# A new order of stages in the first half of an 8-core graph, expert and slicing kernel

## The chip, the cores and the metric

The kernel runs on one Trainium2 chip, the same program on 8 cores, each with its own sixteen of 128 graphs. The metric is the device time of one execution in microseconds: that of the slowest core. Nothing is sent between the cores.

## The reference, cut to what matters

Four residual layers stand one behind the other, on `x` of 128 graphs with 64 nodes and 128 features:

```python
x = x + elu(softmax(where(adj > 0, e0, -9e15)) @ Wh)            # graph attention, layer 0
x = x + shared(ln(x)) + sum_e mask_e * expert_e(ln(x))          # 1 shared + 8 experts, gelu, top-2 router
x = x + gelu(softmax(where(adj > 0, leaky(e1), -1e20), axis=1) @ h)   # graph attention, layer 1
x = x + slicing(ln(x))                                          # softmax slices, a scan in both directions, projections
```

Each layer first normalises its input. Every expert, the shared one too, is `gelu(x @ W1 + b1) @ W2`, with 128 features, 512 hidden values and 128 outputs; all eight are computed for all rows, and the router's mask weights them. The slicing layer needs the product of two of its weights, `W_x` and `W_slice`, divided by a temperature: this is data of the weights alone.

## The kernel before, in words

A core has 1024 rows: 8 tiles of 128, in two groups of four tiles (512 rows). A name such as A14 is a stage of the first group, A14' the same stage of the second. Each of the five engines has its own function per stage, and an order written out by hand, the strings of `FIRST_ORDER` (line 86 on), says in which order it runs through them; `in_order` walks the string. `H-3` calls stage H with 3. Between the engines there are only semaphores. The second half has such strings of its own (`LAST_ORDER`), which stay as they are.

The stages that matter here:

- A0 to A2: statistics (VectorE, L141), moments (L148, L151), the root on GpSimd (A1, L417), the normalised rows `xh_a` (L157). A3: transposition to `hT_a` on TensorE (L564), copied by ScalarE (L659). A4: pair scores on TensorE (L173, L176) and on VectorE the mask `keep_a` from the adjacency (L781). A5: masked scores and row maxima (L165, L182, L184). E6: exponentials on ScalarE (L671). A6, A7, A8: the product Wh (L576), the transposed probabilities (L583), the attention product (L589), with ScalarE's copies L664 and L679. A7 on VectorE is a reciprocal (L790); A9 divides into `z_a` (L795) and takes the minimum `ez_a` (L798). A10 is its exponential (L685), A11 the elu and the residual (L802, L804), B11 and A12 the statistics of the second normalisation, with the root on GpSimd (L421), A13 the rows (L157), A14 the transposition (L596, copy L689), A15 the router logits (L603, copy L694) and on VectorE the split of the rows into `h2hi` and `h2lo` (L820, L822). A16, A17, R-0, R-1 rank the experts on VectorE (L841 to L871), with one exponential on ScalarE (L699). A18 and A19 transpose the mask and multiply it with the biases.
- W-e: the weights of expert e (0 is the shared one) are loaded by SyncE into one of two buffers `w_stage` (512 KB), cast to `w_hi` by VectorE (L876), and the rest `w_lo` is subtracted by GpSimd (L425). The load of W-e waits until `w_lo` of expert e-2 is done.
- H-e: the hidden layer of expert e on TensorE, 4 banks with three matmuls each (L524 to L526); ScalarE takes two gelus from each bank (L642, L643), VectorE subtracts `g_lo` (L-e, L743), which frees the bank for the next expert. Y-e: the second layer, 48 matmuls (L539 to L541). T-e: VectorE adds it to X (L752, L759).
- P0-0: GpSimd centres `W_x` (L481) once the six slicing loads (SyncE's K2) are there; TensorE multiplies it with `W_slice` (L625, L627) into a bank; VectorE divides (P1-0, P1-1, L906 to L913) into `weff`, later split (P1-2, P1-3). P1-4 is a minimum over `neg_a` (L927), P2 its exponential and sign. P3 splits a bias row in three. P4, P5, P6 cast and split the weights of the last layer (`wfx`, `inw`, `wo`): ScalarE the high part (L713, L717, L723, L726), GpSimd the low one (L488, L492, L497).
- Hot-n: n dummy matmuls of zeros into a bank that nobody reads (L612), to keep TensorE occupied.
- C0 to C12: the third layer. For the first group it runs between the experts of the second.
- Z0: GpSimd clears the 38 semaphores of the first stages.

An expert's second layer waits for the one before it to be added (`added`), and at the first one also for `weff`, since `weff`'s product lies in the same bank.

## Time and profile before

| what | value |
|---|---|
| runs | 325.55, 336.65, 324.06 us; median 325.55 |
| the profiled execution | 324.1 us |
| its span, slowest core (core 6) | 322.4 us |
| spans of the eight cores | 318.8 to 322.4 us |
| TensorE busy | 285.7 us (89%) |
| VectorE busy | 244.1 us (76%) |
| ScalarE busy | 204.0 us (63%) |
| GpSimd busy | 100.6 us (31%) |

Times in the rows are microseconds from the start of the span. In a row of a timeline stand start, duration, engine, line, operation, output and inputs, and how often; in brackets the idle time of the engine ahead of it, and what ended it. PE is TensorE, PEld its weight load, ACT ScalarE, DVE VectorE, POOL GpSimd, SPq the DMA issues of SyncE. PEclk is the granted clock of TensorE, 1.00 for 2.4 GHz and 0.50 for 1.2 GHz.

### The profile page before, as it was taken

What the parts mean: (1) busy time and instruction counts of PE and PEld (TensorE: products, weight loads), DVE (VectorE), ACT (ScalarE), POOL (GpSimd) and SP (SyncE); (2) the same over time, 40 slices, a digit from 0 to 9 for tenths busy, and PEclk for the clock granted to TensorE, in tenths of its full rate; (3) what the DMA queues carried; (4) which work ended last, traced back from release to release, by engine and by line L of the source; (5) the groups of instructions that cost most, each with busy time, mean ns of one, the idle gap of its engine ahead of it and who ended that gap; (6) DMA issues with size and microseconds to landing.
All of it is one profiled execution on the core that took longest, in us unless ns stands there. A gap on an engine that the chain in (4) does not pass through costs nothing.

```text
span 322.4 us, 7410 instructions; the slowest of 8 cores (318.8 to 322.4 us)
## 1 busy us (share of the span) xinstructions
PE 285.7 (89%) x2857; PEld 188.7 (59%) x2894; DVE 244.1 (76%) x624; ACT 204.0 (63%) x366; POOL 100.6 (31%) x113
## 2 busy tenths in 40 slices
PE   7778799889989999896576599989999999999996
PEld 3444385866766658674255365485555466666564
DVE  5385887889999684897998789984979984699520
ACT  1400999999999999995357385894246564322331
POOL 5340722427604004314213123132071214533210
PEclk9976999999999999999999999999999999999999
DMA  4993162030141000000000000000000000000000
GB/s 106 207 243 87 59 212 66 11 124 2 35 127 57 2 3 2 1 2 0 2 0 3 0 2 19 0 8 2 1 2 18 0 5 14 16 11 2 8 12 16
DMA packets 8618, 12.00 MB, mean 37 GB/s; under 512 B 3771, under 2 KB 5317, under 8 KB 8582
## 3 DMA queue, kind: packets, MB, share of 16 engines
q1 hardware_dynamic: 8582, 11.51, 13.1%
q8 instruction: 23, 0.38, 0.5%
q14 instruction: 13, 0.11, 0.1%
HBM read 10.62 MB, written 0.52 MB: 35 GB/s over the span
## 4 chain that ended last, share of the span: by engine, by line
PE 31%; DVE 12%; issue 5%; POOL 2%; ACT 1%; SPq 1%; DMA 1%; ACTq 0%; POOLq 0%; DVEq 0%
PE bank L1062 6%; PE bank L1063 6%; PE bank L1061 5%; PE bank L1242 2%; PE bank L1285 2%; PE bank L1299 2%; POOL swbd L1425 1%; PE bank L1222 1%; PE bank L1259 1%; PE bank L1191 1%; DVE cv L1555 1%; DVE U L1492 1%; DVE rowmax_d L1458 1%; SPq L1648 1%; PE bank L1126 1%
## 5 line engine op out<-in xcount | busy, mean ns | idle before, releaser
L743 DVE TENSOR_TENSOR g_lo<-bank,g_hi 128x512 bf16<-128x512 f32 x72 | 46.5, 682 | 9.4 <-ACT bank L643 9.0
L642 ACT ACTIVATE g_hi<-bank,b 128x512 bf16<-128x512 f32 x72 | 51.2, 711 | 1.7 <-PE bank L526 1.2
L539 PE MATMUL bank<-w_hi,g_hi 128*128 128x128 bf16 x288 | 49.1, 219 | 0.7 <-DVE g_lo L743 0.5
L643 ACT ACTIVATE bank<-bank,b 128x512 f32<-128x512 f32 x72 | 49.6, 689 | 0.0
L541 PE MATMUL bank<-w_hi,g_lo 128*128 128x128 bf16 x288 | 49.1, 219 | 0.0
L540 PE MATMUL bank<-w_lo,g_hi 128*128 128x128 bf16 x288 | 49.1, 219 | 0.0
L539 PEld LDWEIGHTS bank<-w_hi,g_hi 128*128 128x128 bf16 x288 | 28.2, 98 | 2.3 <-DVE g_lo L743 0.8
L525 PE MATMUL bank<-h2lo,w_hi 128*128 128x512 bf16 x71 | 26.9, 379 | 2.9 <-DVE g_lo L743 2.2
L540 PEld LDWEIGHTS bank<-w_lo,g_hi 128*128 128x128 bf16 x288 | 28.2, 98 | 1.2
L541 PEld LDWEIGHTS bank<-w_hi,g_lo 128*128 128x128 bf16 x288 | 28.2, 98 | 0.0
L425 POOL TENSOR_TENSOR w_lo<-w_stage,w_hi 128x1024 bf16<-128x1024 f32 x9 | 19.5, 2173 | 25.6 <-DVE w_hi L876 25.4
L526 PE MATMUL bank<-h2hi,w_lo 128*128 128x512 bf16 x71 | 26.9, 379 | 0.1
L1425 POOL TENSOR_TENSOR swbd<-em_d,rden_d 64x512 f32<-64x512 f32 x8 | 12.3, 1543 | 40.0 <-DVE rden_d L1472 40.0
L524 PE MATMUL bank<-h2hi,w_hi 128*128 128x512 bf16 x58 | 22.1, 381 | 1.0 <-DVE g_lo L743 0.8
L1434 POOL TENSOR_TENSOR xd<-xtok,fd 128x512 f32<-128x512 f32 x8 | 10.0, 1249 | 39.9 <-DVE attT_c L1602 39.9
L759 DVE SCALAR_TENSOR_TENSOR X<-bank,mask,X 128x128 f32<-128x128 f32 x64 | 17.9, 340 | 4.3 <-PE bank L541 3.9
L1417 POOL TENSOR_TENSOR delta<-diag,dtm 128x512 f32<-128x512 f32 x16 | 18.1, 1151 | 5.2 <-DVE dtm L1535 4.6
L492 POOL TENSOR_TENSOR inw_lo<-inw_stage,inw_hi 128x1168 bf16<-128x1168 f32 x4 | 9.6, 2409 | 24.4 <-ACT inw_hi L717 24.4
L1062 PE MATMUL bank<-UT_lo,inw_hi 128*128 128x512 bf16 x40 | 15.2, 379 | 0.6 <-issue 0.5
L1063 PE MATMUL bank<-UT_hi,inw_lo 128*128 128x512 bf16 x40 | 15.2, 379 | 0.0
L1062 PE MATMUL bank<-inw_lo,UT_hi 128*128 128x16 bf16 (+1 forms) x64 | 14.7, 274 | 0.4 <-issue 0.3
L612 PE MATMUL bank<-zeros 128*128 128x512 bf16 x38 | 13.7, 521 | 1.5 <-DVE zeros L879 1.2
(295 smaller groups left out, 702.8 us busy)
## 6 DMA issues: line engine op xcount, KB each, us to landing
w_stage<-in_experts SPq DMA_DIRECT2D x9, 512.0 KB, 4.3
inw_stage<-in_in_wT SPq DMA_DIRECT2D x4, 584.0 KB, 6.5
wo_stage<-in_hy_outT SPq DMA_DIRECT2D x4, 256.0 KB, 5.2
X<-in_x SPq DMA_DIRECT2D x2, 256.0 KB, 5.2
out_x<-X SPq DMA_DIRECT2D x8, 64.0 KB, 1.6
adj_a<-in_adj SPq DMA_DIRECT2D x1, 256.0 KB, 4.0
W_x<-in_W_x SPq DMA_DIRECT2D x1, 256.0 KB
adj_c<-in_adj SPq DMA_DIRECT2D x1, 256.0 KB, 7.5
```

What stands on the lines that cost most here:

```text
L425: pool.tensor_tensor(m.w_lo[:, e, :], m.w_stage[e % 2][:], m.w_hi[:, e, :], ALU.subtract).then_inc(k_.w_lo, 1)
L524: pe.matmul(psH[k][:], m.w_hi[:, e, f], m.h2hi[:, at], start=True, stop=False)
L525: pe.matmul(psH[k][:], m.w_hi[:, e, f], m.h2lo[:, at], start=False, stop=False)
L526: pe.matmul(psH[k][:], m.w_lo[:, e, f], m.h2hi[:, at], start=False, stop=True).then_inc(c.hidden_ps, 1)
L539: pe.matmul(out, m.g_hi[e % 3][:, k, tok(t)], m.w_hi[:, e, d], start=(k == 0), stop=False)
L540: pe.matmul(out, m.g_hi[e % 3][:, k, tok(t)], m.w_lo[:, e, d], start=False, stop=False)
L541: last = pe.matmul(out, m.g_lo[e % 3][:, k, tok(t)], m.w_hi[:, e, d], start=False, stop=(k == FFC - 1))
L642: act.activation(m.g_hi[e % 3][:, k, :], psH[k][:], ACT.Gelu, bias=bias)
L643: act.activation(psH[k][:], psH[k][:], ACT.Gelu, bias=bias).then_inc(c.gelu, 1)
L743: dve.tensor_tensor(m.g_lo[e % 3][:, k, :], psH[k][:], m.g_hi[e % 3][:, k, :], ALU.subtract).then_inc(p.lo, 1)
L1062: pe.matmul(out, l_hi, r_lo, start=False, stop=False)
L1063: return pe.matmul(out, l_lo, r_hi, start=False, stop=stop)
```

## The change

The five strings of `FIRST_ORDER` are new. W-1's cast goes from ahead of the attention division to behind the normalisation A13, `weff` (P1-0, P1-1) goes behind the ranking; SyncE loads the slicing weights ahead of the second expert; ScalarE's cast P5-0 goes ahead of the first gelu; many of the casts and splits are placed otherwise between the experts. GpSimd's subtraction W-1 waits also for the first group's second normalisation, W-2 for the second group's first one. Most dummy matmuls between the attention product and A14 become Warm-0, Warm-1 and Warm-2, of which each waits for a step of the chain. The slicing-weight product uses bank 7 (`bC`), and A18 waits for `weff` in place of the first Y. The memsets of `h3hi` and `h3lo` become a stage of their own (P0-2). ScalarE runs one exponential on 128 values at the start of the second half.

```diff
@@ -84,19 +84,19 @@
 
 
 FIRST_ORDER = {
-    "tensor": """Hot-12 Hot-1 Hot-1 K1 A3 A4 A6 Hot-7 A7 A8 Hot-6 P0-0 Hot-8 Hot-3 A14 A15 Hot-2 H-0 A3' H-1 Y-0 H-2 Y-1 A18 H-3
-        A4' A19 H-4 A6' Y-2 Y-3 A7' A8' H-5 Y-4 H-6 Y-5 A14' H-7 A15' Y-6 H-8 Y-7 H-0' Y-8 A18' H-1' Y-0' A19' H-2' C3
-        Y-1' H-3' C4 H-4' Y-2' H-5' C6 Y-3' Y-4' H-6' C8 Y-5' H-7' Y-6' H-8' Y-7' C12 Y-8'""",
-    "scalar": """K0 A3 E6 A6 A7 A10 A14 A15 A16 H-0 A3' P3-0 H-1 H-2 M0 A18 H-3 H-4 P3-1 E6' A6' P6-0 A7' P5-0 P5-1 A10' H-5 H-6
-        A14' P3-2 H-7 A15' P2-0 A16' H-8 H-0' A18' P6-1 H-1' H-2' P4-0 C3 M0' H-3' H-4' C6 P5-2 H-5' P5-3 C7 H-6' C8
-        H-7' H-8' P6-2 C12 P6-3""",
-    "gpsimd": """P1-0 P1-1 P1-2 P1-3 K0 A1 W-0 P0-0 A12 A1' P1-4 W-1 W-2 W-3 W-4 W-5 W-6 A12' P1-5 W-7 W-8 P5-0 P5-1 P6-0 P6-1
-        P0-1 C1 P5-2 P4-0 P5-3 Z0 C10 P6-2 P6-3""",
-    "vector": """K0 A0 A1 A2 A4 K1 A5 W-0 W-1 A7 A9 A11 B11 A12 P1-0 P1-1 A13 W-2 A0' A15 A16 A1' A17 A2' L-0 P3-0 R-0 W-3 L-1
-        R-1 L-2 C4 P1-2 A4' W-4 L-3 M2 A5' T-0 T-1 P3-1 W-5 W-6 T-2 L-4 A7' T-3 A9' A11' B11' A12' W-7 L-5 P1-4 A13' W-8
-        L-6 T-4 T-5 L-7 A16' A15' A17' T-6 R-0' L-8 R-1' T-7 L-0' T-8 C0 C1 L-1' P2-0 C2 M2' T-0' L-2' L-3' T-1' C5 L-4'
-        T-2' T-3' L-5' P1-3 C7 T-4' L-6' T-5' C9 L-7' C10 T-6' C11 L-8' C12 T-7' T-8'""",
-    "sync": """K0 K1 W-0 W-1 K2 K3 P6-0 W-2 P1-0 P6-1 P0-0 P5-0 W-3 P5-1 W-4 W-5 W-6 W-7 W-8 P6-2 P7-0 P1-1 P5-2 P5-3 P6-3""",
+    "tensor": """Hot-12 Hot-1 Hot-1 K1 A3 A4 Hot-7 A6 A7 A8 Hot-5 Warm-0 P0-0 Warm-1 Warm-2 A14 A15 Hot-2 H-0 A3' H-1 Y-0 H-2 A4'
+        A6' Y-1 A18 A7' A8' A19 H-3 Y-2 H-4 Y-3 H-5 A14' Y-4 A15' H-6 Y-5 H-7 Y-6 H-8 Y-7 H-0' Y-8 A18' H-1' A19' Y-0'
+        H-2' Y-1' C3 H-3' C4 H-4' Y-2' H-5' Y-3' C6 Y-4' C8 H-6' Y-5' H-7' Y-6' H-8' C12 Y-7' Y-8'""",
+    "scalar": """K0 A3 E6 A6 A7 A10 A14 A15 P5-0 A16 H-0 H-1 A3' H-2 E6' A6' M0 P3-0 A18 A7' P6-0 P5-1 A10' H-3 H-4 P3-1 H-5 A14'
+        P2-0 A15' P4-0 A16' H-6 H-7 H-8 P6-1 H-0' A18' H-1' P5-2 H-2' M0' C3 H-3' H-4' C6 P3-2 C7 H-5' C8 H-6' P5-3 H-7'
+        H-8' C12 P6-2 P6-3""",
+    "gpsimd": """P1-0 P1-1 P1-2 P1-3 K0 A1 P0-0 P1-4 W-0 A12 A1' W-1 W-2 P1-5 W-3 P5-0 W-4 W-5 A12' P0-1 P6-0 W-6 W-7 W-8 P5-1 C1
+        C10 P6-1 P5-2 Z0 P5-3 P0-2 P4-0 P6-2 P6-3""",
+    "vector": """K0 A0 A1 A2 A4 K1 A5 A4' W-0 A7 A9 A11 B11 A12 A0' A13 W-1 W-2 A15 A16 A1' P1-0 A17 A2' P1-4 L-0 R-0 W-3 L-1 A5'
+        R-1 P1-1 W-4 L-2 A7' A9' M2 W-5 T-0 T-1 A11' P3-0 L-3 B11' A12' T-2 L-4 A13' W-6 W-7 T-3 L-5 C4 A16' A15' T-4
+        W-8 L-6 A17' T-5 L-7 T-6 R-0' L-8 R-1' T-7 L-0' T-8 C0 P1-2 L-1' M2' C1 T-0' C2 P1-3 L-2' L-3' P3-1 C5 P2-0 L-4'
+        T-1' T-2' C7 T-3' L-5' T-4' C9 C10 L-6' T-5' C11 L-7' T-6' L-8' C12 T-7' T-8'""",
+    "sync": """K0 W-0 K1 K2 W-1 K3 W-2 P5-0 P0-0 W-3 P6-0 P6-1 P5-1 W-4 P1-0 W-5 W-6 W-7 W-8 P5-2 P6-2 P5-3 P7-0 P1-1 P6-3""",
 }
 
 POOL_BUILDS = 6
@@ -422,6 +422,10 @@
 
             def W(_g, e):
                 pool.wait_ge(k_.w_hi, e + 1)
+                if e == 1:
+                    pool.wait_ge(s.normed2, 1)
+                elif e == 2:
+                    pool.wait_ge(s.normed, GROUPS)
                 pool.tensor_tensor(m.w_lo[:, e, :], m.w_stage[e % 2][:], m.w_hi[:, e, :],
                                    ALU.subtract).then_inc(k_.w_lo, 1)
 
@@ -473,9 +477,10 @@
 
             def P0(_g, k):
 
-                if k == 0:
+                if k == 2:
                     pool.memset(m.h3hi[:], 1.0)
                     pool.memset(m.h3lo[:], 0.0).then_inc(m.end_rows, 1)
+                elif k == 0:
                     pool.wait_ge(w.slice, 16 * len(m.slicing))
                     ends = m.W_x_end[:].rearrange("p (h d) -> p h d", d=1).to_broadcast([HP, HEADS, LASTD])
                     pool.tensor_tensor(m.W_x[:, :, 0:LASTD], m.W_x[:, :, 0:LASTD], ends, ALU.subtract).then_inc(w.centred, 1)
@@ -530,8 +535,6 @@
                 unit = E9 * g + e
                 after(pe, p.lo, FFC * unit + FFC)
                 after(pe, u.added, unit - 1)
-                if unit == 0:
-                    pe.wait_ge(w.weff, 1)
                 for t in range(TPG):
                     out = psY[(E9 * g + e) % 2][:, tok(t)]
                     for k in range(FFC):
@@ -544,6 +547,7 @@
 
             def A18(g):
                 after(pe, s.routed, g + 1)
+                pe.wait_ge(w.weff, 1)
                 after(pe, v.xlo, g - 1)
                 for t in range(TPG):
                     last = pe.transpose(bC[0:EXPERTS, tok(t)], m.mask[:, t, :], m.ident[:])
@@ -611,6 +615,11 @@
                 for _ in range(n):
                     pe.matmul(psH[FFC - 1][:], m.zeros[:, 0:P], m.zeros[:], start=True, stop=True)
 
+            def Warm(_g, k):
+                pe.wait_ge((s.z, s.x1, s.veps2)[k], 1)
+                for _ in range((4, 5, 4)[k]):
+                    pe.matmul(psH[FFC - 1][:], m.zeros[:, 0:P], m.zeros[:], start=True, stop=True)
+
             def K1(_g):
 
                 pe.wait_ge(q.scores, 16 * 4)
@@ -622,13 +631,13 @@
                 pe.wait_ge(w.slice, 16 * len(m.slicing))
                 pe.wait_ge(w.centred, 1)
                 pe.wait_ge(k_.ones, 1)
-                pe.matmul(psY[0][:], m.end_row[:], m.b_slice[:], start=True, stop=False)
+                pe.matmul(bC[:], m.end_row[:], m.b_slice[:], start=True, stop=False)
                 for h in range(HEADS):
-                    last = pe.matmul(psY[0][:, h * HP:(h + 1) * HP], m.W_x[:, h, :], m.W_sT[:], start=False,
+                    last = pe.matmul(bC[:, h * HP:(h + 1) * HP], m.W_x[:, h, :], m.W_sT[:], start=False,
                                      stop=(h == HEADS - 1))
                 last.then_inc(w.eff_ps, 1)
 
-            stages = dict(Hot=Hot, K1=K1, H=H, Y=Y, A18=A18, A19=A19, A3=A3, A4=A4, A6=A6, A7=A7, A8=A8, A14=A14, A15=A15, P0=P0)
+            stages = dict(Hot=Hot, Warm=Warm, K1=K1, H=H, Y=Y, A18=A18, A19=A19, A3=A3, A4=A4, A6=A6, A7=A7, A8=A8, A14=A14, A15=A15, P0=P0)
             in_order(FIRST_ORDER["tensor"], stages | second_layer_tensor(pe, m))
 
         @block.scalar
@@ -910,7 +919,7 @@
             def divided():
                 dve.wait_ge(w.cold, 2)
                 dve.wait_ge(w.eff_ps, 1)
-                dve.tensor_tensor(per_head(m.weff[:]), per_head(psY[0][:]),
+                dve.tensor_tensor(per_head(m.weff[:]), per_head(bC[:]),
                                   m.itemp[:].rearrange("p (h g) -> p h g", g=1).to_broadcast([P, HEADS, SLICES]),
                                   ALU.mult).then_inc(w.weff, 1)
 
@@ -1402,6 +1411,7 @@
 
             stages = dict(Fa=Fa, Fe=Fe, Fc=Fc, Ft=Ft, DT=DT, De=De, X=Xc, Xs=Xs, DA=DA, Z=Z, Sx=Sx, Sq=Sq, Sc=Sc, Sd=Sd,
                           Se=Se)
+            act.activation(m.var[:], m.minus_half[:, 0:1], ACT.Exp)
             in_order(LAST_ORDER["scalar"], stages | second_layer_scalar(act, m))
 
         @block.gpsimd
```

## Rows read from the trace of the kernel before

**Rows 1.** Busy us by stretch, core 6: length, PE, PEld, DVE, ACT, POOL, PEclk, DMA, GB/s.

```profile
20.00:24.00 4.00, 4.00 (x16) 2.87 (x14) 3.08 (x13) 0.29 (x1) 0.66 (x1) 0.50 0.91 221
...
40.00:50.00 10.00, 9.89 (x119) 7.68 (x120) 8.77 (x28) 9.54 (x18) 2.13 (x1) 1.00 0.55 184
...
140.00:146.00 6.00, 5.95 (x69) 4.36 (x67) 5.79 (x19) 5.49 (x10) 1.01 (x1) 1.00 0.00 0
```

**Rows 2.** Timeline of ScalarE, core 6.

```profile
31.65 0.18 ACT L694 COPY logits<-bank 128x32 f32<-128x32 f32 x1 [0.74 <-PE bank L603]
32.45 0.23 ACT L699 ACTIVATE rw<-rw 128x32 f32<-128x32 f32 x1 [0.62 <-DVE rw L842]
...
33.99 0.69 ACT L642 ACTIVATE g_hi<-bank,b 128x512 bf16<-128x512 f32 x1
...
64.80 2.23 ACT L717 CAST inw_hi<-inw_stage 128x1168 bf16<-128x1168 f32 x2
...
152.97 1.28 ACT L1319 ACT_TABLE_LOAD   x1
```

**Rows 3.** Timeline of TensorE, core 6, 15 to 31 us.

```profile
15.11 1.16 PE L589 MATMUL bank<-wh_a,attT_a 128*128 128x128 f32 x8 [0.86 <-ACT attT_a L679]
...
19.44 1.76 PE L625 MATMUL bank<-b_slice,end_row 1*128 1x512 f32 x2 [1.88 <-issue]
21.13 3.67 PE L627 MATMUL bank<-W_sT,W_x 64*128 64x64 f32 x16
24.73 3.17 PE L612 MATMUL bank<-zeros 128*128 128x512 bf16 x7
...
29.40 0.89 PE L596 MATMUL bank<-ident,xh_a 128*128 128x128 f32 x4
```

**Rows 4.** Timeline of VectorE, core 6, 15 to 76 us.

```profile
15.41 2.21 DVE L876 CAST w_hi<-w_stage 128x1024 bf16<-128x1024 f32 x1 [2.33 <-DMA w_stage<-in_experts]
...
17.73 0.69 DVE L795 TENSOR_TENSOR z_a<-bank,rden_a 128x512 f32<-128x512 f32 x1
18.45 1.18 DVE L798 TENSOR_SCALAR ez_a<-z_a 128x512 f32<-128x512 f32 x1
...
25.30 0.69 DVE L913 TENSOR_TENSOR weff<-bank,itemp 128x512 f32<-128x512 f32 x1 [1.73 <-PE bank L627]
25.91 1.11 DVE L157 TENSOR_SCALAR xh_a<-X,mv_a,rstd_a 128x128 f32<-128x128 f32 x4
...
66.82 0.43 DVE L798 TENSOR_SCALAR ez_a<-z_a 128x512 f32<-128x512 f32 x1
...
74.57 1.41 DVE L927 TENSOR_SCALAR neg_a<-neg_a 128x16 f32<-128x16 f32 x1
```

**Rows 5.** Timeline of GpSimd, core 6.

```profile
17.44 1.90 POOL L481 TENSOR_TENSOR W_x<-W_x,W_x_end 64x1016 f32<-64x1016 f32 x1 [0.37 <-DMA rows<-in_out_b]
23.34 1.02 POOL L421 TENSOR_TENSOR rstd_a<-veps_a,minus_half 128x4 f32<-128x4 f32 x1 [4.00 <-DVE veps_a L151]
...
73.81 2.13 POOL L425 TENSOR_TENSOR w_lo<-w_stage,w_hi 128x1024 bf16<-128x1024 f32 x1
```

**Rows 6.** Timelines of VectorE and TensorE, core 4, around A14.

```profile
24.73 1.10 DVE L157 TENSOR_SCALAR xh_a<-X,mv_a,rstd_a 128x128 f32<-128x128 f32 x4
...
25.89 0.66 PE L596 MATMUL bank<-ident,xh_a 128*128 128x128 f32 x4 [0.67 <-DVE xh_a L157]
```

**Rows 7.** Timeline of SyncE's DMA issues, core 6.

```profile
5.87 0.90 SPq L352 DMA_DIRECT2D w_stage<-in_experts  x2
...
10.01 0.29 SPq L352 DMA_DIRECT2D rows<-in_out_b  x1
```

**Rows 8.** DMA issues by line: KB each, median us from issue to landing.

```profile
w_stage<-in_experts SPq DMA_DIRECT2D x9, 512.0 KB, 4.3
inw_stage<-in_in_wT SPq DMA_DIRECT2D x4, 584.0 KB, 6.5
...
W0T<-in_W0T SPq DMA_DIRECT2D x1, 64.0 KB, 2.4
```

## The prediction, made blind

> **What bounds the kernel now.** I first read the busy time of each engine by stretch, then the timelines of VectorE, TensorE, ScalarE and GpSimd of the slowest core (core 6) up to 160 us, and last the DMA issues. Three stretches can be told apart.
>
> From about 40 to 146 us ScalarE is the bound. Of the eleven stretches between those times the first and the last are shown [rows 1]: it is idle for 10.00 - 9.54 = 0.46 us in the first, 0.51 us in the last, and 2.7 us in all eleven. TensorE is nearly as full (9.89 of 10 us in the first), but what ends this stretch is the string of gelu activations. So whatever delays the first gelu moves the end one for one, and any ScalarE instruction taken out of the stretch shortens it.
>
> Before 34 us no engine is full. There one chain sets the time: scores of the first group, softmax, the product with Wh, the division `z_a`, the elu, the statistics, the normalisation, the transposition A14, the router, and the first gelu at 33.99 us [rows 2]. In this chain the reader is to see four places where a step stands behind work that isn't its own:
> - The product with Wh ends at 15.11 + 1.16 = 16.27 us [rows 3], but `z_a` begins at 17.73 us, because VectorE runs the cast of the second expert's weights (W-1) from 15.41 for 2.21 us [rows 4].
> - The elu's minimum `ez_a` takes 1.18 us while GpSimd centres `W_x` (17.44 to 19.34); the same instruction takes 0.43 us for the other group [rows 4, 5].
> - GpSimd has the root ready at 23.34 + 1.02 = 24.36 us [rows 5], but the normalisation begins at 25.91, after `weff`, which waits for the slicing-weight product on TensorE until 25.30 [rows 4].
> - The normalisation ends at 25.91 + 1.11 = 27.02, but A14 begins at 29.40 [rows 4, 3]: TensorE is still in its dummy products. They run at half clock (0.50 granted from 20 to 24 us [rows 1], which is 1.2 GHz): seven take 3.17 us, 0.45 each [rows 3], so 0.23 at full clock. On core 4, whose dummies were done in time, A14 begins 0.06 us behind the normalisation (24.73 + 1.10 = 25.83, 25.89) [rows 6].
>
> After 150 us comes the slicing layer, which the change touches in one activation only.
>
> **The change part by part.** All sums are made against the profiled execution, 324.1 us on core 6 (its span is 322.4, 1.7 us lie around it).
>
> *Front chain on VectorE.* W-1 goes behind the normalisation, so `z_a` can begin at about 16.3: -1.4 us. The adjacency mask of the second group (A4') and W-0 stand there instead, where VectorE was waiting anyway. Whether `ez_a` runs free depends on GpSimd, which now centres `W_x` first, builds a mask, and only then subtracts W-0. The slicing loads are now issued ahead of W-1. The last was issued at 10.01 us, and centring began only at 17.44, released by that load [rows 5, 7]. A load with little ahead of it lands 2.4 us after its issue [rows 8]: without W-1's 512 KB ahead the slicing loads can be there at 12.5 by my estimate, at 17.4 at worst. With 12.5, centring (1.90) and the subtraction (2.13 [rows 5]) and the mask between them end at about 17.4, just where `ez_a` begins. The bounds are 0 and -0.75; I take -0.4. `weff` leaves the chain for a place behind the second rank step: -1.55 (25.91 - 24.36). Statistics of the second group fill the wait for GpSimd instead of following it. So the normalisation ends about 3.35 us earlier, near 23.7.
>
> *TensorE's dummies and the slicing product.* From 16.27 on TensorE has 5 dummies, 4 gated by `z`, the slicing product, 5 gated by the residual and 4 gated by the variance. The slicing product took 1.76 + 3.67 = 5.4 us at half clock [rows 3], so about 2.7 at full. All at full clock: 16.3 + 2.1 + 2.7 + 2.1 = 23.2, ahead of the normalisation, and A14 waits for nothing. If the clock falls behind the slicing product, the nine last dummies take 4.1: A14 is about 1.4 us late. If the slicing product runs at half clock too, TensorE is free at 16.3 + 2.1 + 5.4 + 4.1 = 27.9, 4.2 us late. TensorE's idle time just ahead of the slicing product, 1.88 us before [rows 3], goes away, which speaks for the first two. Behind the three new waits (for `z`, the residual, the variance) stand the slicing product and A14; each is met before A14's own operand is there, so the waits themselves cost nothing. Since the slowest of eight cores counts, I take 1.0 us late, where it was 2.38: -1.4.
>
> *ScalarE's cast P5-0* (input projection, first part) now stands between the copy of the logits and the router's exponential. The copy ended at 31.83 and the exponential began at 32.45 [rows 2]; a cast takes 1.1 us (2.23 for two [rows 2]). It fills 0.6 and delays the rest by +0.5, if its load is there. That load is issued behind W-2's, which waits for GpSimd's W-0: about 18 us, and with a median of 6.5 us to landing [rows 8] it is there at 24.5, when the logits come at about 26. Sum of the front: -1.4 -0.4 -1.55 -1.4 +0.5 = -4.25. I count -4.0, since another core may then be the last.
>
> *The full stretch.* P5-0's 1.1 us leave it: -1.1. All other ScalarE work is only reordered, and I find the same number of switches between exponential and gelu. The new order can at best take out the 2.7 us of idle time, and can add some; I take -0.5, with bounds -2.0 and +2.5. The first block of exponentials of the second group now comes two experts earlier. It must find its row maxima ready: these wait for the pair scores, which stand on TensorE behind expert 2's first layer, done by my count while gelu 2 runs, with half a microsecond to spare.
>
> *Moves that I cost at nothing.* GpSimd's new wait of W-1 (for the first normalisation) is met when its turn comes; that of W-2 (for the second) holds back a mask build, W-3 and, through the buffers, the loads of W-4 and later, by 2 us that experts 1 and 2 cover. W-1 stands behind the second group's root (A1') and so starts only after VectorE has both casts behind it; experts 1 to 8 each find their low part ready because an expert takes ScalarE about 4.4 us (eight activations, of which eighteen fill 10 us [rows 1]) and the subtraction 2.1. The large loads (P1-0) go behind W-4's, needed by the scaling of the output projection some 15 us later. The wait for `weff` goes from the first expert's second layer to the mask transposition (A18), which is behind expert 1's second layer on TensorE; without that cover it costs 0.5. The memsets of `h3hi` and `h3lo` move to the end of GpSimd's order, behind its semaphore clearing; two experts' gelus cover them, and if that is too little the last copies come at most 1 us later. The exponential in front of the last block takes the table load of 1.28 us at 152.97 [rows 2] into time in which ScalarE is idle; VectorE is busy with its own queue there, so I expect 0, at best -0.5.
>
> *A wait that the new order can bring.* `ez_a`, from 18.45, ends at 19.63, 0.29 us behind GpSimd's centring (19.34). A minimum over 16 columns takes 1.41 us from 74.57 and ends at 75.98, when GpSimd's subtraction from 73.81 ends at 75.94 [rows 4, 5]. So VectorE's small SBUF operation waited out GpSimd's whole instruction. The same 16-column minimum (P1-4) now stands between the second group's normalisation and the first `g_lo`, at the moment when the end of that normalisation lets GpSimd start W-2. If GpSimd is first, it costs up to 2.1 us; I take 0, as VectorE's next instruction needs no semaphore from another engine, and keep it as a rival. The Trainium skill, "SBUF — State Buffer", section "Who interferes with whom", states this as a rule: the two engines share one pair of ports as an exclusive lock, and whoever starts first holds it for a whole instruction. By that rule rival 2 stands or falls with the order of two starts; by a mere sharing of bandwidth it would cost a few tenths. The rows agree with the lock.
>
> **Sum.** 324.1 - 4.0 - 1.1 - 0.5 = 318.5 us. Against the median of the runs shown, 325.55, that is 2.2% less, against the profiled execution 1.7%.
>
> **The rivals.**
> 1. *The clock falls all the same.* The slicing product's narrow products run at half clock on one of the cores, as on core 6 now, and A14 is 4.2 us late instead of 1.0: +3.2, 321.7 us. For it: 0.50 granted right through that product [rows 1]. Against: TensorE is no longer idle in front of it.
> 2. *GpSimd first.* GpSimd's W-2 begins ahead of the 16-column minimum, which is held for 2.1 us with the first `g_lo` group behind it; expert 1's first layer waits, and ScalarE, by my count 0.4 us ahead of need, runs dry for about 1.7: 320.2 us. Against: VectorE issues the minimum directly behind the normalisation, GpSimd only after a semaphore.
> 3. *Everything clears.* No core loses clock, `ez_a` is free, half of the idle time goes: -1.0 -0.35 -1.05, about 316.1 us.
> 4. *Weights come late, and it is slower than before.* The casts W-3 and W-8 stand on VectorE directly in front of a `g_lo` group, and VectorE takes its queue in order. W-3's load is issued together with three loads for the last layer. A weight load lands after 4.3 us in the median [rows 8], but W-1's, issued together with W-0's from 5.87 us, was there only at 15.41, some 9.1 us after the stretch of the two issues began [rows 4, 7]. If both come 4.8 us late, ScalarE loses 9.6: 328.1 us. It decides from 5.6 us of lateness in the two together. Against: by my count VectorE reaches each of them about 5 us after its load is issued, and the median load is there by then.
>
> **How the numbers follow.** Chances: forecast 0.50, clock 0.22, GpSimd first 0.09, all clear 0.13, late weights 0.06. The forecast's own range is 316.8 to 320.3. The 80% range reaches down over most of "all clear" and up over the clock rival and part of what lies above: 315.2 to 323.8. By 2% (about what a measurement of this kernel can tell from no change) of 325.55 the limits are 319.0 and 332.1: 0.3 of the forecast's 0.50, all of "all clear" and little else make faster 0.47; slower over 2% needs late weights with something more, 0.04; the rest, 0.49, lies within.
>
> **What would show it.** Right: `z_a` within 0.2 us of the end of the Wh product; the normalisation ending near 23.7 and A14 at most 1.4 behind it; the first gelu near 30 on the slowest core; 2 us less from the first to the last gelu of the experts; the slicing layer as long as before. Wrong: dummies of 0.45 us right up to A14; VectorE waiting for `w_stage` ahead of a `g_lo` group; ScalarE idle over 1 us between gelus.

## The result, and the profile after

The changed kernel takes 321.3 us (median of 320.48, 321.16, 321.44 and 323.44). The ratio to the kernel before, run beside it, is 0.987, with an interval of 0.983 to 0.992: 4.1 us less of a median of about 325.5, or 1.3%, which is within the 2% either way. The forecast was 318.5, its own range 316.8 to 320.3 and the 80% range 315.2 to 323.8. The profiled execution is the one of 323.44 us, the slowest of the four, while that of the kernel before (324.1) was its fastest, so their spans lie closer together than the medians do. All medians and ratios from here on leave out the slow executions, those with one die at a lower clock or over 1.5% above the fastest of the same kernel (the profile of e2 is of one of the latter, 324.12 us).

The spans of its cores (view by core: span and mean granted clock):

```profile
core 0: 315.2 us, clock 1.000
core 1: 321.7 us, clock 0.968
...
core 6: 320.7 us, clock 0.962
```

The other five end between 315.7 and 317.6. The median of the eight spans went from 320.6 to 316.5, the slowest only from 322.4 to 321.7. In each of the four executions the slowest core is the one with the lowest or second lowest mean clock (0.963 to 0.973). Core 0 is the one whose clock never fell before the last microseconds, and there the chain is nearly the one of the sum. VectorE on core 0, timeline, to be read against [rows 4]:

```profile
16.12 0.69 DVE L804 TENSOR_TENSOR z_a<-bank,rden_a 128x512 f32<-128x512 f32 x1 [3.16 <-PE bank L593]
16.85 0.73 DVE L807 TENSOR_SCALAR ez_a<-z_a 128x512 f32<-128x512 f32 x1
...
22.36 1.12 DVE L157 TENSOR_SCALAR xh_a<-X,mv_a,rstd_a 128x128 f32<-128x128 f32 x4 [0.36 <-POOL rstd_a L421]
...
28.01 2.83 DVE L157 TENSOR_SCALAR xh_a<-X,mv_a,rstd_a 128x128 f32<-128x128 f32 x4 [0.40 <-POOL rstd_a L417]
30.77 0.16 DVE L936 TENSOR_SCALAR neg_a<-neg_a 128x16 f32<-128x16 f32 x1
```

GpSimd on core 0, timeline:

```profile
27.87 2.12 POOL L429 TENSOR_TENSOR w_lo<-w_stage,w_hi 128x1024 bf16<-128x1024 f32 x1
30.99 2.13 POOL L429 TENSOR_TENSOR w_lo<-w_stage,w_hi 128x1024 bf16<-128x1024 f32 x1 [1.00 <-DVE xh_a L157]
```

TensorE on core 0, timeline, against [rows 3]:

```profile
14.86 1.16 PE L593 MATMUL bank<-wh_a,attT_a 128*128 128x128 f32 x8 [0.86 <-ACT attT_a L688]
...
17.89 1.12 PE L634 MATMUL bank<-b_slice,end_row 1*128 1x512 f32 x2
18.94 2.00 PE L636 MATMUL bank<-W_sT,W_x 64*128 64x64 f32 x16
20.87 2.12 PE L621 MATMUL bank<-zeros 128*128 128x512 bf16 x9
23.53 0.66 PE L600 MATMUL bank<-ident,xh_a 128*128 128x128 f32 x4 [0.55 <-DVE xh_a L157]
```

The product with Wh ends at 16.02 and the division follows 0.1 later; the normalisation ends at 23.48, and A14 stands 0.05 behind it. The first gelu is at 28.24 us. Core 1, timeline of TensorE, shows what the slowest core did instead:

```profile
13.18 1.13 PE L580 MATMUL bank<-W,hT_a 128*128 128x128 f32 x8 [1.40 <-DMA W<-in_L_gnn_W]
...
17.02 2.08 PE L593 MATMUL bank<-wh_a,attT_a 128*128 128x128 f32 x8 [0.86 <-ACT attT_a L688]
18.88 2.34 PE L616 MATMUL bank<-zeros 128*128 128x512 bf16 x5
...
22.40 1.12 PE L634 MATMUL bank<-b_slice,end_row 1*128 1x512 f32 x2
23.45 2.03 PE L636 MATMUL bank<-W_sT,W_x 64*128 64x64 f32 x16
25.41 3.72 PE L621 MATMUL bank<-zeros 128*128 128x512 bf16 x9
28.97 0.60 PE L600 MATMUL bank<-ident,xh_a 128*128 128x128 f32 x4
```

A6 waits 1.40 us for its weights (their load now stands behind W-0's 512 KB), the product with Wh takes 2.08 instead of 1.16, and nine dummies at 0.41 each in the mean hold A14 for 2.74 us behind the normalisation (25.12 + 1.11). The granted clock of this core is 0.50 from 15.0 to 21.9 us and again from 25.3 to 28.7; the slicing product between them runs at full clock (3.1 us from 22.40). First gelu: 33.63. Over the eight cores it comes at 29.90 in the mean (31.66 before) and 33.63 at the latest (33.99 before).

From the first to the last gelu of the expert layer it is 109.55 to 109.66 us on six cores, 111.06 to 111.44 on seven before. Core 2 needs 110.66, core 6 111.84. The stretch from 32 to 58 us by core (length, busy times, then the granted clock) says why:

```profile
core 0: us, PE busy (x) PEld busy (x) DVE busy (x) ACT busy (x) POOL busy (x), PEclk, DMA share, GB/s
32.00:58.00 26.00, 23.61 (x243) 16.68 (x241) 21.01 (x54) 25.81 (x50) 11.24 (x12) 1.00 0.52 170
...
core 2: us, PE busy (x) PEld busy (x) DVE busy (x) ACT busy (x) POOL busy (x), PEclk, DMA share, GB/s
32.00:58.00 26.00, 23.68 (x234) 16.69 (x237) 20.99 (x52) 25.57 (x49) 12.25 (x12) 0.93 0.63 177
...
core 6: us, PE busy (x) PEld busy (x) DVE busy (x) ACT busy (x) POOL busy (x), PEclk, DMA share, GB/s
32.00:58.00 26.00, 22.18 (x187) 14.64 (x188) 20.02 (x51) 24.44 (x47) 13.26 (x13) 0.87 0.55 156
```

A mean of 0.93 is one spell at 0.50 (1.2 GHz), here from 51.5 us. On no core of the kernel before did the clock fall between 40 and 150 us. From the last gelu on (slicing layer) nothing moved on most cores of both kernels: 177.3 to 177.7 us to the end of the span. On core 1 it is 178.5, beside a clock of 0.50 for 10.2 us from 175.5. So the slowest core of this execution has 0.4 us less to the first gelu than the slowest core before, 1.45 less in the gelus and 1.15 more in the slicing layer: together the 0.7 between the spans.

### The profile page after: what moved, and what is told of

Same layout as the page of the kernel before. It is cut to its first block, busy times and chain, and to the rows that moved or that the text cites. A ratio compares the mean times of both kernels' runs of the same rounds, so it can differ in the third digit from the quotient of the medians.

```text
span 321.7 us, 7453 instructions; the slowest of 8 cores (315.2 to 321.7 us)
## 1 busy us (share of the span) xinstructions
PE 292.2 (91%) x2895; PEld 190.2 (59%) x2895; DVE 241.3 (75%) x624; ACT 204.3 (64%) x367; POOL 100.0 (31%) x113
## 4 chain that ended last, share of the span: by engine, by line
PE 32%; DVE 12%; issue 4%; POOL 2%; ACT 1%; SPq 1%; DMA 1%; ACTq 0%; POOLq 0%; DVEq 0%
PE bank L1070 6%; PE bank L1072 6%; PE bank L1071 6%; PE bank L1251 2%; PE bank L1294 2%; PE bank L1308 2%; POOL swbd L1435 1%; PE bank L1231 1%; PE bank L1268 1%; PE bank L1200 1%; DVE cv L1565 1%; DVE U L1502 1%; DVE rowmax_d L1468 1%; SPq L1658 1%; PE bank L1135 1%
## 5 line engine op out<-in xcount | busy, mean ns | idle before, releaser
L651 ACT ACTIVATE g_hi<-bank,b 128x512 bf16<-128x512 f32 x72 | 52.0, 722 | 1.8 <-PE bank L531 1.5
L652 ACT ACTIVATE bank<-bank,b 128x512 f32<-128x512 f32 x72 | 50.4, 700 | 0.0
L529 PE MATMUL bank<-h2hi,w_hi 128*128 128x512 bf16 x72 | 27.4, 380 | 1.7 <-DVE g_lo L752 1.4
L429 POOL TENSOR_TENSOR w_lo<-w_stage,w_hi 128x1024 bf16<-128x1024 f32 x9 | 19.5, 2171 | 16.4 <-DVE w_hi L885 15.3
L1070 PE MATMUL bank<-UT_hi,inw_hi 128*128 128x512 bf16 x40 | 15.2, 380 | 0.0
L1070 PE MATMUL bank<-inw_hi,UT_hi 128*128 128x16 bf16 (+1 forms) x64 | 14.9, 277 | 0.0
```

The costliest lines, as they stand in the source:

```text
L529: pe.matmul(psH[k][:], m.w_hi[:, e, f], m.h2hi[:, at], start=True, stop=False)
L651: act.activation(m.g_hi[e % 3][:, k, :], psH[k][:], ACT.Gelu, bias=bias)
L652: act.activation(psH[k][:], psH[k][:], ACT.Gelu, bias=bias).then_inc(c.gelu, 1)
L1070: pe.matmul(out, l_hi, r_hi, start=start, stop=False)
```

## Experiments

Each line gives what was measured: the median; the ratio to the kernel before and its interval; from the profiled execution the first gelu (mean and latest of eight cores), first to last gelu (shortest and longest), and the number of cores whose granted clock falls to 0.50 at 19 to 30 us and at 50 to 57 us.

| kernel | us | ratio | first gelu | gelus | 19-30 | 50-57 |
|---|---|---|---|---|---|---|
| before | 325.5 | 1 | 31.66, 33.99 | 111.1, 112.6 | 8 | 0 |
| change | 321.30 | 0.987 [0.983, 0.992] | 29.90, 33.63 | 109.6, 111.8 | 6 | 2 |
| e4 ungated dummies | 320.50 | 0.985 [0.980, 0.990] | 29.38, 30.95 | 109.6, 111.0 | 6 | 4 |
| e1 products first | 321.11 | 0.985 [0.981, 0.989] | 30.24, 32.65 | 109.6, 110.7 | 8 | 2 |
| e2 slicing product later | 323.31 | 0.989 [0.980, 0.998] | 28.82, 30.01 | 109.9, 114.9 | 5 | 4 |
| e3 both | 324.31 | 0.994 [0.988, 1.001] | 29.62, 30.57 | 109.9, 114.8 | 6 | 4 |
| e9 dummies in the experts | 319.74 | 0.983 [0.979, 0.986] | 29.47, 31.04 | 109.6, 110.2 | 7 | 0 |
| e10 full front | 322.24 | 0.990 [0.984, 0.995] | 28.65, 29.28 | 109.9, 112.7 | 0 | 5 |
| e11 e10 and late dummies | 321.60 | 0.988 [0.981, 0.996] | 28.50, 29.68 | 109.9, 111.6 | 0 | 0 |
| e12 interleaved | 323.99 | 0.996 [0.993, 0.999] | 32.76, 35.66 | 109.6, 110.1 | 5 | 0 |
| e6 cast back | 322.22 | 0.989 [0.984, 0.994] | 29.07, 30.56 | 112.5, 114.3 | 6 | 2 |
| e8 front, VectorE alone | 324.71 | 1.000 [0.995, 1.004] | 31.32, 34.34 | 111.1, 112.8 | 8 | 0 |
| e13 with loads, centring | 328.01 | 1.007 [1.004, 1.011] | 32.42, 33.03 | 111.1, 112.9 | 6 | 0 |
| e14 with memsets too | 322.83 | 0.995 [0.992, 0.998] | 29.96, 30.78 | 111.1, 112.8 | 7 | 0 |

### What holds the slowest core: four variants of the front

**e4_old_dummies** puts the ungated dummies of the kernel before into the new order.

```diff
-Hot-5 Warm-0 P0-0 Warm-1 Warm-2 A14
+Hot-6 P0-0 Hot-8 Hot-3 A14
```

> The changed kernel with the dummy products of the kernel before between the attention product and A14 (6, the slicing product, 8, 3, none of them gated by the chain) in place of the 5 and the gated 4, 5 and 4. If the gating is what keeps the clock: idle time ahead of the slicing product returns, the clock is at half on more cores than in the change, A14 is 1 to 4 us behind the normalisation on the worst core and the time rises by 1 to 2 us. If the gating does nothing: same time, 321, since 17 dummies are as many as 18.

Measured 0.985, and six cores fall at 19 to 30 us as in the change: the gate of the dummies makes no difference that can be measured.

**e1_products_first**, **e2_slice_later** and **e3_both** take the two suspects on core 1 apart: the late weights of A6 (SyncE), and the narrow slicing product in the front (TensorE). e3 has both edits.

```diff
-K0 W-0 K1 K2 W-1 K3
+K0 K1 W-0 K2 W-1 K3
...
-Hot-5 Warm-0 P0-0 Warm-1 Warm-2 A14 A15 Hot-2 H-0 A3'
+Hot-5 Warm-0 Warm-1 Warm-2 A14 A15 Hot-2 H-0 P0-0 A3'
```

> The changed kernel with one swap on SyncE: the five loads of K1 (router weights, biases, W1) go ahead of the first expert's 512 KB again. Theory 1 (late products): on core 1 of the changed kernel TensorE waited 1.4 us for these loads ahead of the product Wh, its clock then fell, and the attention product, the dummies and A14 came late; without the wait every core begins that product within 0.7 us of its masked scores, none has the half clock at the attention product, and the slowest core's span falls from 319 to 322 to about 318: 319.5 us. Theory 2 (slicing product): the clock falls behind the narrow slicing product on some core of every execution whatever the loads do, so the slowest core stays at 319 to 320 and the time within 0.3% of the change's.

> The changed kernel with TensorE's slicing product moved from the chain ahead of A14 to the gap behind the first expert's hidden layer, where TensorE waits 2.1 us for the second group's normalised rows. Theory 1 (late products): A14 still comes 1 to 3 us behind the normalisation on the cores that waited for the loads, the time stays at about 321. Theory 2 (slicing product): with wide dummies alone A14 follows the normalisation by less than 0.2 us on all eight cores, the first gelu comes at 28 to 29.5 us there, and the time falls by 1.5 to 2.5 us. The product takes 2.7 us of a gap of 2.1, so A3' and the second expert's hidden layer come up to 0.6 us later, which costs ScalarE nothing to 0.5 us.

> Both edits of the two runs before. Each theory expects that what remains is the common chain: first gelu at 28 to 29.5 us on every core, slowest span about 317, time about 318.5 us, 2.5 to 3 us below the change. If neither wait nor slicing product is the cause, the time stays at 321.

In e1 no core waits for A6's weights any more, the clock still falls at 19 to 30 us on all eight cores, and the time is the change's. The swap has a price of its own: the slicing loads land later, the centring begins at 12.9 to 14.9 us (12.2 to 14.3 in the change), and on three cores the minimum `ez_a` takes 2.1 to 2.3 us. In e2 and e3 A14 is within 0.06 us of the normalisation on all eight cores, so the front gets what was expected, but the clock still falls on five and six cores, the longest way from first to last gelu grows to 114.9 us, and the time is no better. So neither late weights nor the slicing product in the front is the cause by itself: where TensorE no longer has that product it stands idle (1.6 to 2.5 us on the cores of e2, 1.1 to 3.3 in e3), and the product then fills a sparse place inside the expert layer. The theory behind e3's 318.5 us fell.

### Filling the sparse places

**e9_cover_late** leaves the front as it is and puts wide dummies into TensorE's holes in the expert layer, in banks that nobody reads just then.

```diff
-H-0 A3' H-1
+H-0 Cov-8 A3' H-1
...
-Y-1 A18 A7' A8' A19 H-3
+Y-1 A18 Cov-2' A7' Cov-3' A8' A19 H-3
```

> The change, with wide dummy products in the holes that TensorE has inside the expert layer: eight ahead of A3' (2.08 us idle on core 0), two ahead of A7' and three ahead of A8' (0.59 and 0.86 us idle). Theory 1 (the new order brings the second group's narrow products A18 A7' A8' A19 together with idle time between them, the clock falls right behind them at about 50 us, and each such fall costs the core 1.1 us): no core shows a granted clock of 0.50 between 32 and 58 us, first to last gelu is 109.6 us on every core, where the change has 110.7 to 111.8 on two cores, and the slowest core is about 1 us shorter, 320.3 us. Theory 2 (what falls there follows from where the clock fell in the front, not from what TensorE does at 45 to 50 us): falls between 50 and 58 us on as many cores as in the change and its variants so far (two to four of eight), time 321.0 to 321.5 us.

Measured 319.74 us, all four runs between 319.63 and 320.56. The same stretch as above, windows of e9:

```profile
core 2: us, PE busy (x) PEld busy (x) DVE busy (x) ACT busy (x) POOL busy (x), PEclk, DMA share, GB/s
32.00:58.00 26.00, 24.70 (x246) 16.94 (x244) 21.14 (x54) 25.81 (x49) 12.73 (x13) 1.00 0.57 163
```

It is 1.00 on all eight, and the gelus take 109.58 to 109.61 us on seven (110.23 on core 0, whose clock fell at 26.1, before A3'). Over all kernels: with the new order on TensorE and no late dummies 23 of 56 cores fall at 50 to 57 us; with them (e9, e11, e12) none of 24; with the old order (before, e8, e13, e14) none of 32. So it is the stretch A18 A7' A8' A19 with the waits in it, and not what happened in the front: filling the waits ahead of A7' and A8' is enough. What the narrow products there do by themselves is not shown. A core that falls there alone needs 1.1 us more. e9 is below both kernels, though its interval overlaps that of the change.

**e10_front_full** takes the slicing product out of the front as e2 does and closes all of TensorE's holes up to A14.

```diff
-pe.wait_ge((s.z, s.x1, s.veps2)[k], 1)
-for _ in range((4, 5, 4)[k]):
+pe.wait_ge((s.z, s.zexp, s.x1, s.veps2, s.rstd2)[k], 1)
+for _ in range((8, 6, 7, 4, 4)[k]):
...
-Hot-5 Warm-0 P0-0 Warm-1 Warm-2 A14 A15 Hot-2 H-0 A3'
+Hot-5 Warm-0 Warm-1 Warm-2 Warm-3 Warm-4 A14 A15 Hot-2 H-0 P0-0 A3'
```

> The change without the slicing product in the front (it stands ahead of A3'), and 34 wide dummies instead of 18 from the end of the Wh product on, gated five times, so that TensorE has no hole until the normalisation ends. Theory 1 (narrow products and holes on TensorE between 16 and 24 us bring the clock down on most cores): the granted clock stays at 1.00 from 19 to 30 us on every core on which it was 1.00 at 16 us, A14 within 0.1 us of the normalisation there, first gelu at 28.2 to 28.7 us, the slowest core 1 to 2 us shorter than in the change, 319.5 to 320.3 us. Theory 2 (the clock falls all the same): the 29 gated dummies take 13 us instead of 6.3 on a core whose clock falls, A14 is 3 to 6 us late there, and the time is 323 to 326 us.

Windows of 19 to 30 us, e10:

```profile
core 1: us, PE busy (x) PEld busy (x) DVE busy (x) ACT busy (x) POOL busy (x), PEclk, DMA share, GB/s
19.00:30.00 11.00, 10.21 (x60) 4.54 (x58) 9.74 (x36) 4.32 (x7) 3.44 (x3) 1.00 0.40 106
core 2: us, PE busy (x) PEld busy (x) DVE busy (x) ACT busy (x) POOL busy (x), PEclk, DMA share, GB/s
19.00:30.00 11.00, 10.14 (x58) 4.21 (x57) 9.77 (x36) 5.14 (x9) 4.12 (x3) 1.00 0.30 94
```

All eight cores read 1.00 there; in the change these two read 0.71 and 0.84. The first gelu is at 29.28 us on the latest core, 4.7 earlier than in the kernel before. The time, 322.24, is not better than the change's: the slicing product now stands ahead of A3', where it delays H-1 (0.35 us on a core with no fall), and the clock falls at 31 to 36 or 50 to 57 us on seven cores. The granted clock did what theory 1 said; the time that was expected with it did not come.

**e11_front_and_late** adds the dummies ahead of A7' and A8' to e10.

> The full front and the dummies ahead of A7' and A8' together (ahead of A3' stands the slicing product). If theory 1 holds in both places: no granted clock of 0.50 between 19 and 58 us on cores that were at 1.00 at 16 us, all spans within 316 to 318 us, time 319 to 319.6 us. If it holds in the late place alone: as the run with the full front, less 1 us. If in neither: 323 to 326 us.

The falls at 50 us are gone, those at 32 us stay on two cores, one run has 320.27 us, the median is 321.60. The 319 to 319.6 us expected for both places did not come.

**e12_interleaved** keeps the slicing product in the front and puts one wide dummy behind each pair of its narrow products, with the dummies of e9.

```diff
                 for h in range(HEADS):
                     last = pe.matmul(bC[:, h * HP:(h + 1) * HP], m.W_x[:, h, :], m.W_sT[:], start=False,
                                      stop=(h == HEADS - 1))
+                    pe.matmul(psH[FFC - 1][:], m.zeros[:, 0:P], m.zeros[:], start=True, stop=True)
```

> The change with the dummies inside the expert layer, and in the front the eight pairs of narrow slicing products with one wide dummy behind each pair (5 dummies and 4 gated ones ahead of the slicing product, 8 within it, 4 gated by the variance behind it: 21 instead of 18). Theory 1 (it is the narrow products, standing alone, that bring the clock down at 20 to 24 us): on the cores that were at 1.00 at 16 us the granted clock stays at 1.00 up to 30 us, A14 begins within 0.3 us of the normalisation's end, the first gelu at 28.0 to 28.8 us, the slowest core about 1 us shorter than with the dummies of the expert layer alone (319.7 us), so 318.7 us. Theory 2 (wide dummies between them don't help): falls at 20 to 24 us on five cores as there, and since 3 more dummies stand in the front at half clock, 319.7 to 321 us.

It was the worst of this group, 323.99, and theory 1 fell. TensorE on its core 3, timeline:

```profile
19.66 0.43 PE L643 MATMUL bank<-W_sT,W_x 64*128 64x64 f32 x2
20.02 0.39 PE L645 MATMUL bank<-zeros 128*128 128x512 bf16 x1
...
22.32 0.69 PE L643 MATMUL bank<-W_sT,W_x 64*128 64x64 f32 x2
22.95 0.61 PE L645 MATMUL bank<-zeros 128*128 128x512 bf16 x1
...
26.81 1.91 PE L621 MATMUL bank<-zeros 128*128 128x512 bf16 x4
28.52 1.06 PE L600 MATMUL bank<-ident,xh_a 128*128 128x128 f32 x4
```

The clock falls at 20.8 us in the middle of a string without a hole, and since the string is longer at half clock, A14 is 4.7 us late. Neither string has a hole worth the name; what differs from the full front, where the clock held on all eight cores from 19 to 30 us, is above all the narrow products in it. No run tells apart what it is about them: their 64 columns, their 64 rows or their type, f32, where the dummies are bf16.

### Where the gain in the front comes from

**e8_front_alone** puts two moves of VectorE's front order, W-1's cast and the scaling of the slicing product behind the normalisation, into the kernel before; **e13_front_and_loads** adds the slicing loads ahead of W-1's and GpSimd's centring ahead of W-0; **e14_front_memsets** also moves the two memsets, as the change does.

```diff
-K1 A5 W-0 W-1 A7 A9 A11 B11 A12 P1-0 P1-1 A13 W-2
+K1 A5 W-0 A7 A9 A11 B11 A12 A13 W-1 P1-0 P1-1 W-2
...
-K0 K1 W-0 W-1 K2 K3 P6-0
+K0 K1 W-0 K2 W-1 K3 P6-0
-K0 A1 W-0 P0-0 A12
+K0 A1 P0-0 W-0 A12
...
-                if k == 0:
+                if k == 2:
                     pool.memset(m.h3hi[:], 1.0)
                     pool.memset(m.h3lo[:], 0.0).then_inc(m.end_rows, 1)
+                elif k == 0:
```

> The kernel before, with one part of the change alone: on VectorE the cast of W-1 and the scaling of the slicing product stand behind the first normalisation. Theory 1 (VectorE's own work was cleared from the front chain, but TensorE's dummies at half clock, 0.45 us each, set when A14 starts): the product with Wh is followed by the division at once, the normalisation ends about 3 us earlier on each core than in the kernel before, A14 comes 2 us or more behind it on the cores whose granted clock falls, the first gelu comes 1 us earlier in the mean over the cores, and the time falls by 0.5 to 1.3 us. Theory 2 (VectorE's order alone carried the gain in the front): A14 within 0.1 us of the normalisation, the first gelu 2.5 to 3 us earlier, the time about 3 us less than before.

e8 gained nothing that can be measured. The normalisation ends 1.3 us earlier in the mean over the cores (24.32 for 25.63), where 3 were expected; A14, behind a TensorE that still waits for a centred `W_x`, comes 0.4 earlier, and the first gelu 0.3. Its core 1, timeline:

```profile
19.88 2.04 PE L625 MATMUL bank<-b_slice,end_row 1*128 1x512 f32 x2 [2.63 <-issue]
21.86 3.67 PE L627 MATMUL bank<-W_sT,W_x 64*128 64x64 f32 x16
25.46 4.74 PE L612 MATMUL bank<-zeros 128*128 128x512 bf16 x11
30.03 0.60 PE L596 MATMUL bank<-ident,xh_a 128*128 128x128 f32 x4
```

> The kernel before with the change's VectorE order in the front (as in the run that moved only W-1 and the scaling) and, with it, the slicing loads issued ahead of W-1's and GpSimd centring W_x ahead of W-0's subtraction. The dummies stand as in the kernel before, ungated. Theory 1 (that front's loss is that TensorE stands 1.5 to 2.6 us idle for the centred W_x, the clock falls, and 11 dummies take 4.8 us; the order of loads and of GpSimd takes the idle time away): the slicing product begins right behind the six dummies, near 17.4 us, A14 comes on most cores within 1.5 us of the normalisation's end, where it was 2.0 to 5.2 us behind in that run, the first gelu comes 1.5 to 2 us earlier in the mean over the cores, and the time is 1 to 2 us less than before. Theory 2 (the gate of the dummies and the rest of the change are needed): A14 still 3 us or more late on most cores, time as before.

In e13 A14 stands within 1.1 us of the normalisation on all cores, as theory 1 had it, and yet the kernel is slower than before. The product with Wh ends 1.2 to 3.7 us later, so that the normalisation ends 0.8 later in the mean in spite of VectorE's order, and from A14 to the first gelu it is 4.9 to 5.9 us (4.3 to 4.8 before), since `weff` and the statistics now stand there on VectorE. GpSimd, VectorE and TensorE of its core 5, timelines:

```profile
6.26 0.96 POOL L477 MEMSET h3hi<- 128x1024 bf16 x1
7.15 0.96 POOL L478 MEMSET h3lo<- 128x1024 bf16 x1
```

```profile
6.35 2.41 DVE L157 TENSOR_SCALAR xh_a<-X,mv_a,rstd_a 128x128 f32<-128x128 f32 x4 [1.15 <-POOL rstd_a L417]
```

```profile
8.81 0.66 PE L564 MATMUL bank<-ident,xh_a 128*128 128x128 f32 x4 [1.60 <-DVE xh_a L157]
...
12.65 2.08 PE L576 MATMUL bank<-W,hT_a 128*128 128x128 f32 x8 [0.52 <-DVE em_a L165]
```

With P0-0 ahead of W-0 its memsets fall on the very first normalisation, which takes 2.41 us instead of 1.12, and the product with Wh begins at 16.4 to 18.8 us. The memsets explain 1.3 us of that. The rest goes with the clock: it falls at 9.3 to 10.6 us on seven cores (two before, none in e14), and A6 takes 2.08 us there instead of 1.16. On core 7, where it did not fall, the product ends just 1.2 us later. Why it falls is not shown: TensorE waits 0.8 to 2.5 us for the first rows (0 to 1.7 before), and the longest wait is core 7's.

> The kernel before with the whole front of the change but its dummies: VectorE's order, slicing loads ahead of W-1's, GpSimd's centring ahead of W-0, and now also the memsets of h3hi and h3lo at the end of GpSimd's order (in the run without that they fell on the first normalisation, 6.26 to 8.11 us, which took 2.41 us instead of 1.12). Theory 1 (those two memsets alone made that run slow, and the front's gain comes from loads, centring, memsets and VectorE's order together): first normalisation 1.12 us again, the product with Wh begins at 14.6 to 15.4 us, the slicing product right behind the six dummies near 17.4 us, the first gelu comes 2 us earlier in the mean over the cores than in the kernel before, so near 29.5 us, first to last gelu 111.1 to 111.4 us on cores with no fall of the clock there, and the time is 1.5 to 2 us less than before, a ratio near 0.994. Theory 2 (the clock of the slowest core takes the gain in the front): first gelu as early on most cores, but one or two of eight 3 us behind them, ratio 0.998 or more.

e14 has 0.995, as theory 1 had it. The first gelu comes at 29.96 in the mean, 1.7 earlier than before, where 2 was expected; first to last gelu is as before. On core 1 TensorE goes through without a hole, partly at half clock, and is done in time:

```profile
17.22 1.12 PE L626 MATMUL bank<-b_slice,end_row 1*128 1x512 f32 x2
18.27 2.45 PE L628 MATMUL bank<-W_sT,W_x 64*128 64x64 f32 x16
20.66 3.71 PE L613 MATMUL bank<-zeros 128*128 128x512 bf16 x11
24.38 0.66 PE L597 MATMUL bank<-ident,xh_a 128*128 128x128 f32 x4
```

So loads, centring, memsets and VectorE's order together are worth 0.5% without any gate and without the expert order. By the traces the rest of the change's 1.3% lies behind A14: the expert stretch, 1.5 us shorter, and VectorE's queue ahead of the first expert (from A14 to the first gelu 5.92 us on this core, 4.71 in the change, where `weff` and the second group's statistics no longer stand there).

### The price of one cast

**e6_cast_back** puts P5-0 back into the second group's block.

```diff
-A14 A15 P5-0 A16 H-0
+A14 A15 A16 H-0
-A7' P6-0 P5-1 A10'
+A7' P6-0 P5-0 P5-1 A10'
...
-W-3 P5-0 W-4 W-5 A12' P0-1 P6-0
+W-3 W-4 W-5 A12' P0-1 P5-0 P6-0
```

> The change with the cast P5-0 back in the second group's block on ScalarE, ahead of P5-1. Theory 1 (a cast of 1.1 us in the full stretch costs its length, and 0.5 to 0.7 us ahead of the router's exponential): first gelu 0.5 to 0.7 us earlier, first to last gelu 1.1 us longer (110.7 on cores with no fall of the clock), time 0.4 to 0.6 us more than the change. Theory 2 (the cast back there fills time in which ScalarE waits anyway, as the block of the second group's softmax already has the division of TensorE's holes in it): first to last gelu the same, time 0.5 us less than the change.

From A14 to the first gelu it is 4.36 us instead of 4.71, where A14 was on time; from the first gelu to the first one behind the block 24.97 to 25.00 instead of 23.89 to 24.02, on cores whose clock did not fall there. So the cast costs 0.35 in front, and its move saves 1.1 in the block. Another 2 us come from my own edit on GpSimd. Core 2 of e6, GpSimd and VectorE:

```profile
63.09 2.40 POOL L497 TENSOR_TENSOR inw_lo<-inw_stage,inw_hi 128x1168 bf16<-128x1168 f32 x1
```

```profile
64.14 3.05 DVE L157 TENSOR_SCALAR xh_a<-X,mv_a,rstd_a 128x128 f32<-128x128 f32 x4
```

The moved subtraction falls on the normalisation A13', which takes 1.11 us in the change. The two times, 322.22 and 321.30, have overlapping intervals.

## Why the prediction was right or wrong

- **The base.** The sum stood on a profiled execution of 324.1, the fastest one; the kernel before has medians of about 325.0 to 325.5. Against the median 4.1 us were gained, where the sum had 5.6. On 325.5 the same sum would have given 319.9.
- **VectorE's front: right on six cores.** Division 0.1 us behind the product, minimum 0.43 to 1.64 (0.73 on core 0; the bounds were 0.43 and 1.18, and three cores are above them), normalisation ending at 23.4 to 24.9 (23.48 on core 0) for 23.7. On cores 6 and 1 it ends at 25.25 and 26.23, because the product with Wh itself is late.
- **Loads and GpSimd: near.** The centring begins at 12.2 to 14.3, 12.47 on core 0; 12.5 was the estimate.
- **"I take 1.0 us late" for A14, and with it -4.0 for the front: wrong where it counted.** A14 is 0.05 to 0.08 late on four cores, 0.33 to 1.29 on three, 2.74 on the slowest; the first gelu comes 1.8 us earlier in the mean and 0.4 on the latest core. Two parts of the change had no term at all: the load of A6's weights goes behind W-0's (1.40 and 0.95 us of waiting on two cores), and Hot-7 goes ahead of A6, so that it delays the chain itself when the clock is low (core 6: A8 begins at 16.95). The argument "TensorE's idle time ahead of the slicing product goes away" was true and not enough: e12 shows that a string with narrow products and without a hole loses the clock too. With the clock held (e10, which has no slicing product there) the first gelu comes 3.0 us earlier in the mean and 4.7 on the latest core.
- **P5-0: right.** 0.35 and -1.1 for +0.5 and -1.1.
- **The full stretch: right on six cores, and one term missing.** -1.5 us for -1.6: the cast, and 2.3 us of idle time on ScalarE where 2.7 were. I counted the new order of the second group only as ScalarE's; on TensorE it collects narrow products and waits at 45 to 50 us, and every core that falls there gives 1.1 back. e9 shows it.
- **Memsets at nothing: too narrow.** Where they went costs nothing that shows; that they had to go from where they were is worth a normalisation of 2.41 instead of 1.12, and the clock behind it, once GpSimd's order is new (e13).
- **Rivals.** The result, 321.3, lies outside the forecast's own range and beside rival 1 (321.7), but that nearness is luck. Rival 1 was right that the clock falls all the same; its price was not what happened. It had the slicing product at half clock and A14 4.2 us late. On the two slowest cores, 1 and 6, that product ran at full clock, and what was at half clock stood ahead of it (core 1: the product with Wh and five dummies) and behind it (the nine dummies). Rival 2 did not come: the 16-column minimum runs in 0.16 us from 30.77, GpSimd's subtraction starts at 30.99. Its mechanism stands one instruction earlier, as in the kernel before: W-1's subtraction begins at 27.87, and the second group's normalisation from 28.01 takes 2.83 us (3.00 before), where the first group's takes 1.12. Rival 3 came on core 0 alone, in its condition on the clock (span 315.2 us, with the 1.7 around it 316.9). Rival 4 did not come: no cast waits for `w_stage` between the gelus. In its text 9.1 us should be 15.41 - 5.87 = 9.5, which makes its price 329.0 instead of 328.1.
- **The signs.** The division, the slicing layer on most cores and the gelus came as stated, the last with 1.5 us for 2. A14 at most 1.4 us behind and the first gelu near 30 on the slowest core did not come (2.74 and 33.63). Of the signs of being wrong, slow dummies right up to A14 (0.41 us each) stand on core 1; no idle time over 1 us stands between the gelus.

Not tried: the gates of GpSimd's W-1 and W-2 and the early exponential of the last block, each alone; the full front with the slicing product in a dense place; and wide products of f32 in the place of the narrow ones.

## What to carry to other kernels

Price a new order on the engine whose clock can fall as well as on the one that is the bound: list where its narrow products and waits come to stand next to one another, and give each such place a loss and a share of cores. With the slowest of eight as the metric, a front that is clean on most cores is worth what its worst core gives. Clearing one engine's queue gave nothing until the loads, the other engine's order and two memsets went with it (e8, e13, e14), so a part that is tested alone can show nothing of what it is worth with the others.

## What the runs showed of the hardware that was not expected

- Granted clock at 0.50 for 13.7 us on end (20.8 to 34.5 us on core 3 of e12, and as long on three more cores), though TensorE had no hole up to A14; in the full front of e10, with wide dummies alone, it stayed at 1.00 on all eight cores from 19 to 30 us.
- GpSimd's memsets, which read nothing, lengthened VectorE's normalisation from 1.12 to 2.41 us (e13), and its subtraction from 1.11 to 3.05 (e6). The Trainium skill, "SBUF — State Buffer", section "Who interferes with whom", has whoever starts first hold the shared ports for a whole instruction, so that the order of issue decides who waits. The rows agree in that GpSimd's instructions, of which the first began ahead of VectorE's in both (6.26 and 63.09), keep their 0.96 and 2.40 us, and VectorE's alone get longer.
